# Up layer with the second norm held in TensorE and the weights moved past it, DMA-turned hidden parts, an output projection in fp16 parts, and a new order of the first batches and weight tiles

## The edit

The up layer holds 128x128 blocks of the turned norm and passes 512 columns of weights: 48 matmuls a batch in place of 192. Its output has tokens on the partitions, so the bias becomes a row (b_row), the high and low parts go to a ring of three buffers (hid), and four DMA transposes a batch turn them into x2T for the down layer. The projection's operands become fp16 parts, with the scale of the weights found at run time and the scale of the output put into the residual step. VectorE scales 25 of the 32 weight tiles (16 before) and takes the low part of 28 (15 before); the ordering of w_out goes from VectorE to ScalarE; all slots are new. The core of the diff:

```diff
+P_TOP, V_TOP, O_TOP = 2.0 ** 14, 2.0 ** 15, 2.0 ** 15
...
+R_X2TURN = ((1158, 1469, 1810, 2093), (1210, 1596, 1900, 2103), (1341, 1599, 1911, 2119), (1348, 1645, 1950, 2223))
...
-DVE_TILES = (0, 2, 4, 6, 8, 10, 12, 14, 16, 18, 20, 22, 24, 26, 28, 30)
-LOW_BY_DVE = (1, 4, 7, 10, 13, 15, 16, 18, 20, 22, 25, 27, 28, 30, 31)
...
-REST_AT = (406, 0, 454, 480, 0, 521, 524, 0, 544, 564, 0, 612, 649, 0, 690, 0, 0, 776, 0, 834, 0, 892, 0, 926, 958, 0, 995, 0,
...
+DVE_TILES = (0, 1, 2, 3, 4, 5, 6, 7, 8, 9, 11, 15, 16, 17, 18, 19, 20, 21, 22, 23, 24, 25, 27, 28, 29)
+LOW_BY_DVE = (0, 1, 2, 3, 4, 5, 6, 9, 10, 11, 14, 15, 16, 17, 18, 19, 20, 21, 22, 23, 24, 25, 26, 27, 28, 29, 30, 31)
...
+REST_AT = (0, 0, 0, 0, 0, 0, 0, 427, 432, 0, 0, 0, 679, 702, 0, 0, 0, 0, 0, 0, 0, 0, 0, 0, 0, 0, 0, 0, 0, 0, 0, 0)
...
+LORA_TURN_AT = (2, 4, 15)
+LORA_COPY_AT = (13, 54, 110)
+LORA_BHIGH_AT = (8, 9, 10, 364, 517)
+LORA_BLOW_AT = (8, 15, 25, 472, 603)
+WO_ORDER_AT = (12, 14, 15, 72)
+WO_TURN_AT = (162, 170, 236, 256)
...
 
 def build(nc, x, ctx, qw, kw, wo, wuq, wus, bu, wua, wub, wdq, wds, bd, wda, wdb,
@@ -129,7 +131,7 @@
 
         wu_hi, wu_lo = sb("wu_hi", [P, KC, H], F16), sb("wu_lo", [P, KC, H], F16)
         wd_hi, wd_lo = sb("wd_hi", [P, HC, C], F16), sb("wd_lo", [P, HC, C], F16)
-        wo_hi, wo_lo = sb("wo_hi", [P, NN, C], F32R), sb("wo_lo", [P, NN, C], F32R)
+        wo_hi, wo_lo = sb("wo_hi", [P, NN, C], F16), sb("wo_lo", [P, NN, C], F16)
 
...
                             sp.wait_ge(heads_out, n)
-                        sp.dma_start_transpose(pT[:, m], p3[:, m].rearrange("p g a t -> p (g a t)")).then_inc(p_turned, 16)
+                        elif m == 0:
+                            sp.wait_ge(bias_scaled, 4)
+                        sp.dma_start_transpose(pT[:, m], p3[:, m].rearrange("p g a t -> p (g a t)")).then_inc(p_turned[m], 16)
+                for g in range(4):
+                    n = at(s, R_X2TURN[g])
+                    if n is not None:
+                        sp.wait_ge(x2_high, 4 * n + g + 1)
+                        sp.wait_ge(x2_low, 4 * n + g + 1)
+                        if n > 0:
+                            sp.wait_ge(down_done, n)
+                        sp.dma_start_transpose(x2T[:, g], hid[:, (4 * n + g) % HID_RING].rearrange("p a h -> p (a h)")).then_inc(x2_turned[g], 16)
...
+
             def wout_high(m):
                 act.wait_ge(wo_turned, m + 1)
-                act.activation(wo_hi[:, m, :], tb[m % 2][:], ACT.Copy, scale=1.0 / P_TOP).then_inc(wo_high, 1)
+                act.wait_ge(wo_scaled, 1)
+                act.activation(wo_hi[:, m, :], tb[m % 2][:], ACT.Identity, scale=wo_scale[:]).then_inc(wo_high, 1)
+
+            def wout_order(j):
+                if j == 0:
+                    act.wait_ge(wout_in, 16)
+                act.activation(wo_nat[:, j, :].rearrange("p (n g d) -> p n g d", g=NG, d=HD),
+                               wo_raw[:, j, :].rearrange("p (g n d) -> p n g d", g=NG, d=HD), ACT.Copy).then_inc(wo_ordered, 1)
+
+            def bias_row(g):
+                act.wait_ge(scale_steps, SCALE_STEPS)
+                act.wait_ge(bias_row_in, 16)
+                act.activation(b_row[:, 512 * g:512 * g + 512].rearrange("q (i p) -> q i p", i=4),
+                               bias_raw[:, 512 * g:512 * g + 512].rearrange("q (p i) -> q i p", i=4),
+                               ACT.Identity, scale=kap[:, 6:7]).then_inc(bias_scaled, 1)
 
             def lora_a_high():
                 act.wait_ge(scale_steps, SCALE_STEPS)
@@ -562,7 +604,7 @@
                 act.activation(dst, src, ACT.Identity, scale=kap[0:R3, kx:kx + 1]).then_inc(b_high, 1)
 
             def lora_copy(i):
-                dst = (a_up3[:], a_dn3[:, 0:1024], a_dn3[:, 1024:2048])[i]
...
                     act.wait_ge(heads_out, n + 1)
-                    act.activation(oT_hi[:].rearrange("p n t -> p (n t)"), tb[1][:], ACT.Identity,
-                                   scale=v_scales[:, n % 2, 1:2]).then_inc(o_high, 1)
+                    act.activation(oT_hi[:].rearrange("p n t -> p (n t)"), tb[1][:], ACT.Copy,
+                                   scale=1.0 / P_TOP).then_inc(o_high, 1)
...
                     if n is not None:
                         act.wait_ge(ff_read, 4 * n + g + 1)
-                        act.activation(x2_hi[:, HG * g:HG * g + HG, :], z[:, g % 2], ACT.Relu).then_inc(x2_high, 1)
+                        turn, part = divmod(4 * n + g - HID_RING, 4)
+                        if turn >= 0:
+                            act.wait_ge(x2_turned[part], 16 * turn + 16)
+                        act.activation(hid[:, (4 * n + g) % HID_RING, 0, :], z[:, g % 2], ACT.Relu).then_inc(x2_high, 1)
...
                             pe.wait_ge(*up_free[n, g])
                         bank = ff[up_bank[n, g]]
-                        terms = ((wu_hi, xnT_hi), (wu_hi, xnT_lo), (wu_lo, xnT_hi))
-                        for h in range(HG):
-                            cols = slice(P * (HG * g + h), P * (HG * g + h) + P)
-                            for m in range(KC):
-                                for i, (a, b) in enumerate(terms):
-                                    last = pe.matmul(bank[:, P * h:P * h + P], a[:, m, cols], b[:, m, :],
-                                                     start=(h == 0 and m == 0 and i == 0), stop=(m == KC - 1 and i == 2),
-                                                     skip_group_check=True)
+                        terms = ((xnT_hi, wu_hi), (xnT_lo, wu_hi), (xnT_hi, wu_lo))
+                        for m in range(KC):
+                            for i, (a, b) in enumerate(terms):
+                                last = pe.matmul(bank[:], a[:, m, :], b[:, m, 512 * g:512 * g + 512],
+                                                 start=(m == 0 and i == 0), stop=(m == KC - 1 and i == 2))
                         last.then_inc(up_done, 1)
                 for part in range(4):
                     n = at(s, R_DOWN[part])
                     if n is not None:
                         if part == 0:
                             pe.wait_ge(*down_free[n])
-                        pe.wait_ge(x2_low, 4 * n + part + 1)
+                        pe.wait_ge(x2_turned[part], 16 * n + 16)
                         if n == 0:
                             wait_lows(pe, UP_TILES + 4 * part + 3)
-                        terms = ((x2_hi, wd_hi), (x2_lo, wd_hi), (x2_hi, wd_lo))
+                        terms = ((0, wd_hi), (HG, wd_hi), (0, wd_lo))
                         for h in range(HG * part, HG * part + HG):
-                            for i, (a, b) in enumerate(terms):
-                                last = pe.matmul(ff[down_bank[n]][:], a[:, h, :], b[:, h, :],
+                            for i, (k, b) in enumerate(terms):
+                                last = pe.matmul(ff[down_bank[n]][:], x2T[:, part, k + h % HG, :], b[:, h, :],
                                                  start=(h == 0 and i == 0), stop=(h == HC - 1 and i == 2))
...
             def weights_low(t):
                 dve.wait_ge(w_high, t + 1)
@@ -1015,8 +1072,9 @@
                         dve.wait_ge(up_done, 4 * n + g + 1)
                         if 4 * n + g >= 2:
                             dve.wait_ge(x2_low, 4 * n + g - 1)
-                        dve.scalar_tensor_tensor(z[:, g % 2], ff[up_bank[n, g]][:].rearrange("p (h t) -> p h t", h=HG), su[:],
-                                                 b_up[:, HG * g:HG * g + HG].unsqueeze(2).broadcast_to([P, HG, P]),
+                        if n == 0:
+                            dve.wait_ge(bias_scaled, g + 1)
+                        dve.scalar_tensor_tensor(z[:, g % 2], ff[up_bank[n, g]][:], su[:], b_row[:, 512 * g:512 * g + 512],
                                                  ALU.mult, ALU.add).then_inc(ff_read, 1)
 
             def hidden_low(s):
@@ -1024,8 +1082,8 @@
                     n = at(s, R_X2LOW[g])
...
-                        dve.scalar_tensor_tensor(x2_lo[:, HG * g:HG * g + HG, :], z[:, g % 2], 0.0,
-                                                 x2_hi[:, HG * g:HG * g + HG, :],
+                        h = hid[:, (4 * n + g) % HID_RING]
+                        dve.scalar_tensor_tensor(h[:, 1, :], z[:, g % 2], 0.0, h[:, 0, :],
                                                  ALU.max, ALU.subtract).then_inc(x2_low, 1)
 
             def input_stats(s):
@@ -1063,7 +1121,8 @@
                     dve.wait_ge(projected, n + 1)
                     if n >= 2:
                         dve.wait_ge(y_base, n - 1)
-                    dve.tensor_tensor(x1[:, p, :], tb[0][:], xt[:, n % RING, :], ALU.add).then_inc(x1_ready, 1)
+                    dve.scalar_tensor_tensor(x1[:, p, :], tb[0][:], v_scales[:, p, 1:2], xt[:, n % RING, :],
+                                             ALU.mult, ALU.add).then_inc(x1_ready, 1)
                     dve.wait_ge(x1_ready, n + 1)
...
                 n = at(s, R_OLOW)
```

(159 more changed lines are left out.)

80 lines of the change are left out of this document (9 added, 71 removed).

## What the kernel has to compute

```python
def _L0_xattn_ref(q, k, v, q_norm_w, k_norm_w, w_out):
    B, T, C = q.shape                        # 16, 128, 512; head size 32, 16 heads, 4 key heads
    q = _rms_norm(q, q_norm_w)
    k = _rms_norm(k, k_norm_w)
    ...                                      # rotary embedding, heads
    scores = jnp.einsum('bgnqd,bgkd->bgnqk', qg, k) * scale
    scores = jnp.where(causal, scores, jnp.asarray(-1e+30, scores.dtype))
    attn = jax.nn.softmax(scores, axis=-1)
    out = jnp.einsum('bgnqk,bgkd->bgnqd', attn, v)
    out = out.reshape(B, N_HEADS, T, hd).transpose(0, 2, 1, 3).reshape(B, T, C)
    return out @ w_out.T

def _L0_ffn_ref(x1, w_up_q, w_up_scale, b_up, w_up_lora_a, w_up_lora_b, w_down_q, w_down_scale, b_down, ...):
    w_up = dequant4bit(w_up_q, w_up_scale).T         # (512, 2048), scale per 64 columns
    y1 = x1 @ w_up + b_up + x1 @ w_up_lora_a @ w_up_lora_b
    x2 = jax.nn.relu(y1)
    w_down = dequant4bit(w_down_q, w_down_scale).T   # (2048, 512)
    return x2 @ w_down + b_down + x2 @ w_down_lora_a @ w_down_lora_b

x = x + _L0_xattn_ref(_layernorm(x), ctx_512, ctx_512, L0_xattn_q_norm_w, L0_xattn_k_norm_w, L0_xattn_w_out)
x = x + _L0_ffn_ref(_layernorm(x), L0_ffn_w_up_q, ...)
```

## The kernel as it stood

| what | value |
| --- | --- |
| time, median of 3 runs | 517.88 us (517.25 to 518.81) |
| profiled execution | 516.16 us, span 514.4 us |
| PE busy | 471.2 us (92% of the span), 4728 matmuls |
| PE weight load | 335.4 us (65%) |
| DVE / ACT / POOL busy | 353.7 (69%) / 302.4 (59%) / 293.0 us (57%) |
| queue 1 of the DMA | 137744 packets, 51.50 MB, 48.0% of 16 engines |
| chain that ended last | PE 83%; up layer L846 32%, down layer L861 30%, projection L826 8%, tile turning L710 4%, L757 2% |

### Its profile

How to read it: one execution, slowest core, us unless ns; L and a number is a source line. 1 busy time by engine, 2 the same in 40 slices (tenths; PEclk the granted TensorE clock), 3 DMA queues, 4 the chain that set the end, 5 groups by cost and what they waited for, 6 DMA issues and landing times.

```text
span 514.4 us, 12676 instructions
## 1 busy us (share of the span) xinstructions
PE 471.2 (92%) x4728; PEld 335.4 (65%) x4728; DVE 353.7 (69%) x1061; ACT 302.4 (59%) x928; POOL 293.0 (57%) x320
## 2 busy tenths in 40 slices
PE   0285979998989999999999999999999999999997
PEld 0253549465849586868686868686767676768693
DVE  3898565677887976868777777777777775543331
ACT  2477685678686685657575757575757574631210
POOL 4779656834786875656565656565656653550100
PEclk9996797899999999999999999999999999999999
DMA  6936560733773765454755464547475535140100
GB/s 149 398 72 158 134 210 7 171 61 68 114 137 80 134 131 103 98 104 97 106 79 123 72 130 87 115 82 112 84 125 67 107 75 107 43 83 23 20 23 20
DMA packets 140141, 52.87 MB, mean 103 GB/s; under 512 B 130208, under 2 KB 132512, under 8 KB 139520
## 3 DMA queue, kind: packets, MB, share of 16 engines
q1 hardware_dynamic: 137744, 51.50, 48.0%
q10 hardware_dynamic: 2256, 0.40, 0.5%
q0 software_dynamic: 80, 0.16, 0.1%
HBM read 16.39 MB, written 4.19 MB: 40 GB/s over the span
## 4 chain that ended last, share of the span: by engine, by line
PE 83%; DVE 5%; DMA 4%; POOL 2%; SPq 2%; issue 2%; ACT 1%; POOLq 0%
PE ff L846 32%; PE ff L861 30%; PE tb L826 8%; PE ff L710 4%; PE sb L799 2%; PE tb L814 2%; PE ff L757 2%; DMA wd_hi<-in_L_xattn_q_norm_w 1%; SPq L395 1%; DMA xnT<-xn_parts 1%; DVE big L977 1%; POOL big L469 1%; DMA qT<-q 1%; ACT pr L616 1%; DVE wd_lo L966 1%
## 5 line engine op out<-in xcount | busy, mean ns | idle before, releaser
L846 PE MATMUL ff<-xnT,wu_hi 128*128 128x128 f16 x2048 | 178.9, 221 | 3.8 <-DMA xnT<-xn_parts 2.9
L846 PE MATMUL ff<-xnT,wu_lo 128*128 128x128 f16 x1024 | 176.0, 220 | 0.0
L846 PEld LDWEIGHTS ff<-xnT,wu_hi 128*128 128x128 f16 x2048 | 158.1, 99 | 13.4 <-issue 9.7
L861 PE MATMUL ff<-wd_hi,x 128*128 128x512 f16 x512 | 153.0, 380 | 0.0
L616 ACT ACTIVATE pr<-pr,nmax 128x128 f32<-128x128 f32 x256 | 99.1, 389 | 45.8 <-DVE nmax L1087 45.8
L460 POOL TENSOR_TENSOR pr<-pr,rinv 128x512 f32<-128x512 f32 x64 | 68.3, 1070 | 61.1 <-DVE rinv L999 61.0
L846 PEld LDWEIGHTS ff<-xnT,wu_lo 128*128 128x128 f16 x1024 | 101.0, 99 | 0.0
L469 POOL TENSOR_TENSOR big<-pr,big 128x512 f16<-128x512 f32 x64 | 77.3, 1220 | 37.5 <-ACT big L647 36.5
L861 PE MATMUL ff<-wd_lo,x 128*128 128x512 f16 x256 | 97.2, 380 | 0.0
L1087 DVE CUSTOM_DVE_ANT_0 pr<-sb,tabs,score_scale 128x128 f32<-128x128 f32 x256 | 73.9, 345 | 32.8 <-PE sb L799 32.8
L861 PEld LDWEIGHTS ff<-wd_hi,x 128*128 128x128 f16 x512 | 49.1, 100 | 51.7 <-issue 1.1
(11 more groups left out here) (139 smaller groups left out, 673.6 us busy)
## 6 DMA issues: line engine op xcount, KB each, us to landing
xt<-in_x SPq DMA_DIRECT2D x16, 256.0 KB, 3.6
big<-in_L_ffn_w_up_q SPq DMA_DIRECT2D x4, 1024.0 KB, 5.9
big<-in_L_ffn_w_down_q SPq DMA_DIRECT2D x4, 1024.0 KB, 5.3
out<-y SPq DMA_DIRECT2D x16, 256.0 KB, 2.7
kvt<-in_ctx SPq DMA_DIRECT2D x16, 64.0 KB, 3.4
wd_lo<-in_L_xattn_w_out SPq DMA_DIRECT2D x1, 1024.0 KB, 10.9
pT<-big SPq DMA_TRANSPOSE x64, 3.2
wd_hi<-in_L_ffn_w_up_lora_b SPq DMA_DIRECT2D x3, 128.0 KB, 5.4
```

What stands on the lines that cost most here:

```text
L846: last = pe.matmul(bank[:, P * h:P * h + P], a[:, m, cols], b[:, m, :], start=(h == 0 and m == 0 and i == 0), stop=(m == KC - 1 and i == 2 ...
L861: last = pe.matmul(ff[down_bank[n]][:], a[:, h, :], b[:, h, :], start=(h == 0 and i == 0), stop=(h == HC - 1 and i == 2))
```

## Expected

After the start TensorE was taken to bound the kernel. 518 - 9.6 (0.6 us a batch for 16 batches) - 4 (start) + 1 (extra transposes) gave about 505 us, range 494 to 515.

## On the chip

The edit saved 2.9% of the run time.

The changed kernel takes 502.20 us (median of 4 runs, 501.14 to 503.20), the kernel before 517.57 us beside it. The ratio is 0.9708, with a 95% interval of 0.9666 to 0.9750: 15.4 us or 2.9% faster.

The account below looks back on a forecast made before the run.

Parts of the forecast that it names:

- TensorE bounds all but the start: Steady stretch: TensorE busy 50.00 of 50 us at full clock, VectorE 37.37, ScalarE 31.79; at the start VectorE is fuller.
- The up layer was to gain 0.34 us a batch: Up layer in the down layer's 512-column form: 192 x 56 = 10.74 to 48 x 217 = 10.40 us a batch.
- The projection was to gain 0.26 us a batch: Projection: 2.86 us a batch in fp32r should become 12 x 217 = 2.60 us in fp16.
- The start was to gain 4 us: Start: more VectorE tiles, less TensorE and GpSimd work, new order; net gain about 4 us, the least certain term.
- the extra transposes to cost 1: Four more transposes a batch, landing 3.2 us after issue: covered when steady, 1 to 3 us in first and last batch.
- The 13 subtracting matmuls: Start: the change takes 13 subtracting matmuls, about 0.4 us each, off TensorE; part of the 4 us net gain.
- The other side: SyncE's in-order transposes delay hidden parts; down layer waits 1.2 us a batch, 19 us, about 522 us; slower 0.10.

## Afterwards

### Why the prediction was right

The forecast was 505 us in a range of 494 to 515; the kernel took 502.2 us, 15.4 us less than the kernel before beside it. The main cause is TensorE's time per column: passing 512 columns a matmul in the up layer and running the projection in fp16 in place of fp32r shorten every batch by 0.69 us, 11.0 us if each of 16 batches gains it in full. With these two forms put into the old kernel, in its old order and without the new transposes, it took 508.8 us against 517.8, so they bring 9.0 of the 15.4 us by themselves (7 to 13 by the interval), with a batch every 25.22 us as in the changed kernel.

- **TensorE bounds all but the start.** It was busy for 50.00 of 50 us in the middle of both kernels, so each microsecond taken off a batch of matmuls was to show in full. It did: the period went from 25.91 to 25.22 us.
- **The up layer was to gain 0.34 us a batch by passing 512 columns in place of 128.** It gained 0.39 (10.85 to 10.46 us). The estimate was 10.74 - 10.40, both a little low. It left out that the piece behind the attention product is 0.1 us longer (2.79 for 2.68 us before, 2.69 for 2.59 after), which cancels, and it took 217 ns for a matmul of 512 columns, where the up layer's took 216. With 128 columns a matmul put back while the norm stayed held, the changed kernel took 509.4 us and the up layer 10.83 us a batch: the gain comes from fewer and longer matmuls, not from the exchange of the operands. A short matmul took 55.8 ns, one of four times the columns 216 ns, 7 ns less than four short ones. The Trainium skill (TensorE: Matmul & The Clock Gate, "Wait — 56ns, not 53.3ns?") has 55.6 and 215.7 ns, and puts about 2.5 ns of each down to a fixed cost of a matmul at the full clock. The trace agrees in both numbers.
- **The projection was to gain 0.26 us a batch in fp16 in place of fp32r.** It did: 2.84 to 2.86 us became 2.59. With the projection alone in fp16 the old kernel's period fell from 25.91 to 25.63 us and its time by a ratio of 0.9925 (0.9888 to 0.9962).
- **The start was to gain 4 us, and the extra transposes to cost 1.** Start and end together gained 4.4 us, counting 11.0 for the batches, or 6.4, counting the 9.0 that the two forms brought in the old order; 3 were forecast. That the sum came this close is in part luck, as its terms were not right. The 13 subtracting matmuls that the change takes off TensorE were priced at 0.4 us each, 5.2 in all. Leaving 13 out in the old order with both new forms took 4.2 us off TensorE's busy time and 2.6 off the kernel's median (508.8 to 506.3 us); issuing 13 LoRA products twice in the changed kernel put 5.6 us on TensorE and 2.7 on the median (502.2 to 504.9). Neither effect is larger than its uncertainty of 3 to 4 us, so how much of such time is hidden isn't settled. Nor is the worth of the new order: TensorE's idle time from 100 to 175 us went from 4.1 us to none, but from 20 to 60 us it rose from 11.6 to 16.5, and over the whole span it is 43.2 us before and 42.5 after. The old order with both forms and without the 13 matmuls took 506.3 us, 4.1 above the changed kernel, but the profiled executions of the two took 503.3 and 503.2 us. The cost of the extra transposes was put too high: the first is issued at 97 us, and from there to its last matmul TensorE waited for no more than 0.6 us in all, in the last batch too. The 5.2 us that it waited for turned queries (0.8 before) lie ahead of that, and what made them longer stays open.
- **The other side was that SyncE's order of transposes would make the down layer wait 1.2 us a batch.** It didn't come in the steady stretch. From 100 to 498 us TensorE idled for 0.2 us in all. (The time named for this case, 522 us, doesn't follow from its own terms either: 505 and 19 are 524.) The period with the four transposes a batch, 25.22 us, is that of the old kernel with the new forms and without the transposes. They land in 3.1 us and hide behind other matmuls.

The 15.4 us against 12.6 forecast are thus 11.0 for 9.6 in the batches, and 4.4 for 3 in the start and the end, as far as every batch gains in full.

### What to carry to other kernels

Where an engine is busy all the time, take one whole period out of the chain of waits, add up its pieces by kind, and compare the cost per column of each kind: the dearer kind is the gain, and it counts once for every period. A layer held in blocks of 128 can be turned round so that 512 columns pass, if a DMA with room to spare turns its output; check first that another block of matmuls covers the landing time. Work that is removed from a stretch in which the bounding engine also idles may count only in part; here the medians say about half, with an uncertainty as large as the effect. And where a new order takes idle time out of one stretch, add it up over the whole span before calling it a gain: it may have moved.

### What the runs showed of the hardware that was not expected

The granted clock of TensorE in the start differs between executions of kernels with almost the same work there. From 40 to 60 us, with 15.55 us of 20 busy, it was 0.57 in the kernel before, near the lower of its two levels (1.2 GHz of 2.4); in the old order with the new forms it was 1.00 at 15.17 us busy:

```profile
40.00:60.00 20.00, 15.17 (x64) 8.05 (x65) 15.15 (x22) 13.97 (x29) 14.95 (x14) 1.00 0.65 150
```

The matmuls there don't show this difference. The same four turns of a weight tile took 1.05 us in the kernel before, at 0.57,

```profile
47.99 1.05 PE ff L710 x4
...
62.01 0.59 PE ff L710 x4
```

and in the old order with the new forms, at 1.00:

```profile
48.61 1.05 PE ff L710 x4
...
61.51 0.59 PE ff L710 x4
```

In both they took 0.59 us some 13 us later, and both had a granted clock of 1.00 there. So a stretch's granted clock alone doesn't say how fast its matmuls run; their own times do. What made them slow up to 57 us isn't shown here.

Over whole executions the mean clock was 0.964 to 0.997 in 13 runs of the kernel before, whose times went from 514.5 to 522.9 us, and the run at 0.964 was the slowest. In 4 runs of the changed one it was 0.968 to 0.990, and there the run at 0.990 was the slowest. So the mean clock doesn't explain the spread of some us between runs.

The fp32r projection took 237 ns a matmul of 512 columns (12 in 2.84 to 2.86 us), and fp16 216 ns (12 in 2.59 us). Its weight loads took 187 ns against 97. Four bytes an element thus cost only about a tenth more here, not a multiple.
